# Cross-attention by groups of eight heads: float32 scores and values on small tiles of TensorE instead of split parts stacked on the full array

### What is the reference?

```python
# x: (32, 64, 512), ctx_768: (32, 512, 384), all float32, 16 heads of 32
def xattn(x, context, mask, Wq, Wk, Wv, Wo):
    q, k, v = heads(x @ Wq), heads(context @ Wk), heads(context @ Wv)
    scores = einsum('bhid,bhjd->bhij', q, k) * 32 ** -0.5
    scores = where(mask, scores, -max)
    out = einsum('bhij,bhjd->bhid', softmax(scores), v)
    return merge(out) @ Wo
x = x + xattn(layernorm(x), ctx_768, mask, Wq, Wk, Wv, Wo)
x = x + attn(layernorm(x), ...)      # self-attention, 64 queries, causal, rotary
x = x + ffn(layernorm(x), ...)       # top half of the tokens, routed
```

### What does the change do?

Four slots become a group: eight heads of one batch, so 64 groups of the same 256 score blocks. A score block is made by two float32 products on tiles of 32 rows by 64 columns of TensorE; the eight products of a group lie on the eight different tiles. K, V and the transposed probabilities stay float32, without high and low parts, and the values are float32 products on tiles of 128 rows by 32 columns, 32 products a group. The products that make K and V, the transposes and the output projection stay as they were, as split parts. The moves of K and of the queries by DMA, the zeroed rows, the low part of the transposed probabilities and the adding of output parts are gone; ScalarE no longer copies from the K and V banks, VectorE copies them once. The order within a group is new, and so is the end of the stage: the weights of self-attention are loaded a tile earlier, and its first projections stand between the transposes of the last group. The diff is cut to its added lines where a function was replaced as a whole.

```diff
+        LATER = 3 * 4 * DT * D
+        m = Map(nc, kk_at)
+        ctx_a = m("ctx_a", [P, 2, CT, SK], F32R)
+        assert m.at <= kk_at + LATER
+        m = Map(nc, kk_at + LATER)
+        KT_sb = m("K", [P, DT, SK], F32)
+        V_sb = m("V", [P, 2, KT, D], F32)
+        prob = m("prob", [P, 4, SK], F32)
+        PT = m("PT", [P, 4, KT, P], F32)
+        OT_h, OT_l = m("OT_h", [P, DT, BPG, SQ], F32R), m("OT_l", [P, DT, BPG, SQ], F32R)
         PT_end = m.at
-        OT_h, OT_l = m("OT_h", [P, DT, BPG, SQ], F32R), m("OT_l", [P, DT, BPG, SQ], F32R)
+        ctx_b = m("ctx_b", [P, 2, CT, SK], F32R)
+        assert PT_end >= end1, (PT_end, end1)
+        mbias = m("mbias", [P, BPG, SK], F32)
+        mask8 = m("mask8", [P, BPG, SK], U8)
...
-        S_bank, KV_bank, T_bank, PV_bank, Wo_bank = bank[0:2], bank[2:4], bank[4:6], bank[6:8], bank[6]
+        T_bank, PV_bank, KV_bank, S_bank, Wo_bank = bank[0], bank[1], bank[2:4], bank[4:8], bank[4]
...
+        def item_of(q, m):
+            b, a = q // HALVES % BPG, q % HALVES
+            t = 2 + m % 2 if a == 0 else m % 2
+            return "KKVV"[m], t, b if a == 0 else 1 - b
+        def item_place(q, m):
+            kind, t, par = item_of(q, m)
+            return KT_sb[:, t, :] if kind == "K" else V_sb[:, par, t, :]
+        def pe_item(pe, g, q, m, parts=range(CT)):
+            kind, t, par = item_of(q, m)
+            i = GPT * g + q
+            y = ctx_b if par else ctx_a
+            if 0 in parts:
+                if q % HALVES and m == 0:
+                    pe.wait_ge(s_cx, 2 * (BPG * g + q // HALVES + 2))
+                if not (isinstance(i, int) and i < 0 and m < 2):
+                    pe.wait_ge(s_KVe, 4 * i + 3 + m)
+            for c in parts:
+                if kind == "K":
+                    ops = [(w[:, c, t * P:(t + 1) * P], y[:, e, c, :]) for w, e in ((wk_h, 0), (wk_l, 0), (wk_h, 1))]
                 else:
+                    ops = [(y[:, e, c, t * P:(t + 1) * P], w[:, c, :]) for w, e in ((wv_h, 0), (wv_l, 0), (wv_h, 1))]
+                for n, (stat, mov) in enumerate(ops):
+                    ins = pe.matmul(KV_bank[m % 2], stat, mov, start=(c == 0 and n == 0),
+                                    stop=(c == CT - 1 and n == PRODUCTS - 1))
+            if CT - 1 in parts:
+                ins.then_inc(s_KV, 1)
+        def pe_scores(pe, g, q, first):
+            i, b, a = GPT * g + q, q // HALVES, q % HALVES
+            if a == 0:
+                pe.wait_ge(s_qb, BPG * g + b + 1)
+            pe.wait_ge(s_KVe, 4 * i + 2)
+            if not (first and q == 0):
+                pe.wait_ge(s_mx, 4 * i)
+            if q == 1 and not first:
+                pe.wait_ge(s_x1, g + 1)
+            for c in range(2):
+                for r in range(4):
+                    rows = slice(r * HD, (r + 1) * HD)
+                    ins = pe.matmul(S_bank[r][c * SQ:(c + 1) * SQ, :], q_b[rows, b, 2 * a + c, :],
+                                    KT_sb[rows, 2 * a + c, :], start=True, stop=True, tile_position=(r * HD, c * SQ))
+            ins.then_inc(s_S, 1)
+        def pe_values(pe, g, q, first, place=PV_bank):
+            i, z = GPT * g + q, (q - 1) % GPT
+            b, a = z // HALVES, z % HALVES
+            pe.wait_ge(s_Pt, 4 * i)
+            if a == 0:
+                pe.wait_ge(s_KVe, 4 * i + 4)
+            if not (first and q == 1):
+                pe.wait_ge(s_Ol, i - 1)
+            for c in range(2):
                 for kt in range(KT):
+                    for r in range(4):
+                        h = (2 * a + c) * P + r * HD
+                        ins = pe.matmul(place[r * HD:(r + 1) * HD, c * SQ:(c + 1) * SQ], V_sb[:, b, kt, h:h + HD],
+                                        PT[:, r, kt, c * SQ:(c + 1) * SQ], start=(kt == 0), stop=(kt == KT - 1),
+                                        tile_position=(0, r * HD))
+            ins.then_inc(s_PV, 1)
+        def pe_turn(pe, g, q, r, first=False):
+            i = GPT * g + q
+            pe.wait_ge(s_pn, 4 * i + r + 1)
+            if not (first and q == 0 and r == 0):
+                pe.wait_ge(s_Pt, 4 * i + r)
+            for kt in range(KT):
+                ins = pe.transpose(T_bank[:, kt * P:(kt + 1) * P], prob[:, r, kt * P:(kt + 1) * P], ident[:])
+            ins.then_inc(s_T, 1)
+        def pe_outputs(pe, g, place=Wo_bank):
+            pe.wait_ge(s_Ol, GPT * g)
+            pe.wait_ge(s_mx, 4 * GPT * g + 1 if place is Wo_bank else 4 * GPT * g)
+            for n in range(DT):
+                for i, (o, w) in enumerate(((OT_h, wo_h), (OT_l, wo_h), (OT_h, wo_l))):
+                    ins = pe.matmul(place, o[:, n, :, :].rearrange("p a b -> p (a b)"), w[:, n, :],
+                                    start=(n == 0 and i == 0), stop=(n == DT - 1 and i == PRODUCTS - 1))
+            ins.then_inc(s_Wo, 1)
+        def pe_group(pe, g, q, first=False, fill=None):
+            pe_scores(pe, g, q, first)
+            if not (first and q == 0):
+                pe_values(pe, g, q, first)
+            pe_item(pe, g, q, 0)
+            if fill:
+                fill()
+            pe_item(pe, g, q, 1)
+            pe_turn(pe, g, q, 0, first)
+            if q == 0 and not first:
+                pe_outputs(pe, g)
+            pe_item(pe, g, q, 2, (0, 1))
+            pe_turn(pe, g, q, 1)
+            pe_item(pe, g, q, 2, (2,))
+            pe_item(pe, g, q, 3, (0,))
+            pe_turn(pe, g, q, 2)
+            pe_item(pe, g, q, 3, (1, 2))
+            pe_turn(pe, g, q, 3)
+        def act_exp(act, g, q, r):
+            s = 4 * (GPT * g + q) + r
+            act.wait_ge(s_mx, s + 1)
+            act.activation(prob[:, r, :], prob[:, r, :], ACT.Exp, bias=nmx[:, r:r + 1], scale=-1.0,
+                           accum_out=rsum[:, r:r + 1]).then_inc(s_ex, 1)
+        def act_norm(act, g, q, r):
+            s = 4 * (GPT * g + q) + r
+            act.wait_ge(s_ri, s + 1)
+            act.activation(prob[:, r, :], prob[:, r, :], ACT.Copy, scale=rinv[:, r:r + 1]).then_inc(s_pn, 1)
+        def act_turn(act, g, q, r, first=False):
+            i = GPT * g + q
+            act.wait_ge(s_T, 4 * i + r + 1)
+            if r == 0 and not (first and q == 0):
+                act.wait_ge(s_PV, i)
+            act.activation(PT[:, r, :, :].rearrange("p k n -> p (k n)"), T_bank, ACT.Copy).then_inc(s_Pt, 1)
+        def outputs_part(x, q):
+            z = (q - 1) % GPT
+            b, a = z // HALVES, z % HALVES
+            return x[:, 2 * a:2 * a + 2, b, :]
+        def act_outputs(act, g, q, first=False, place=PV_bank):
+            i = GPT * g + q
+            act.wait_ge(s_PV, i)
+            if q == 1 and not first:
+                act.wait_ge(s_Wo, g)
+            act.activation(outputs_part(OT_h, q), place[:, 0:2 * SQ].rearrange("p (c n) -> p c n", c=2),
+                           ACT.Copy).then_inc(s_Oh, 1)
+        def act_group(act, g, q, first=False, fill=None):
+            act_exp(act, g, q, 0)
+            act_exp(act, g, q, 1)
+            if not (first and q == 0):
+                act_outputs(act, g, q, first)
+            act_norm(act, g, q, 0)
+            act_exp(act, g, q, 2)
+            act_norm(act, g, q, 1)
+            if fill:
+                fill()
+            act_exp(act, g, q, 3)
+            act_turn(act, g, q, 0, first)
+            act_norm(act, g, q, 2)
+            act_turn(act, g, q, 1)
+            act_norm(act, g, q, 3)
+            act_turn(act, g, q, 2)
+            act_turn(act, g, q, 3)
+        def dve_max(dve, g, q, r):
+            i, b = GPT * g + q, q // HALVES
+            if r == 0:
+                dve.wait_ge(s_S, i + 1)
+                if q % HALVES == 0:
+                    dve.wait_ge(s_mb, BPG * g + b + 1)
+                settle(dve)
+            dve.tensor_tensor_reduce(prob[:, r, :], S_bank[r], mbias[:, b, :], 1.0,
+                                     3.0e38, ALU.add, ALU.min, nmx[:, r:r + 1]).then_inc(s_mx, 1)
+        def dve_inverse(dve, g, q, r):
+            dve.wait_ge(s_ex, 4 * (GPT * g + q) + r + 1)
+            dve.reciprocal(rinv[:, r:r + 1], rsum[:, r:r + 1]).then_inc(s_ri, 1)
+        def dve_outputs(dve, g, q, place=PV_bank):
+            dve.wait_ge(s_Oh, GPT * g + q)
+            dve.tensor_tensor(outputs_part(OT_l, q), place[:, 0:2 * SQ].rearrange("p (c n) -> p c n", c=2),
+                              outputs_part(OT_h, q).bitcast(F32), ALU.subtract).then_inc(s_Ol, 1)
+        def dve_item(dve, g, q, m):
+            dve.wait_ge(s_KV, 4 * (GPT * g + q) + 5 + m)
+            dve.tensor_copy(item_place(q, m), KV_bank[m % 2]).then_inc(s_KVe, 1)
+        def dve_add(dve, g, place=Wo_bank):
+            dve.wait_ge(s_Wo, g)
+            dve.wait_ge(s_xr, g * 16)
+            dve.tensor_tensor(tok[:, bass.ds(g - 1, 1), :], place.rearrange("p (a n) -> p a n", a=1),
+                              xres[:], ALU.add).then_inc(s_x1, 1)
+        def dve_group(dve, g, q, first=False, fill=None):
```

(188 more changed lines are left out.)

260 lines of the change are left out of this document (45 added, 215 removed).

### What does the profiler show before the change?

How to read it: one execution, slowest core, us unless ns; L and a number is a source line. 1 busy time by engine, 2 the same in 40 slices (tenths; PEclk the granted TensorE clock), 3 DMA queues, 4 the chain that set the end, 5 groups by cost and what they waited for, 6 DMA issues and landing times.

```text
span 1507.7 us, 30588 instructions
## 1 busy us (share of the span) xinstructions
PE 1460.5 (97%) x8760; PEld 1214.7 (81%) x8760; DVE 1035.8 (69%) x2490; ACT 1050.2 (70%) x2228; POOL 760.0 (50%) x878
## 2 busy tenths in 40 slices
PE   7999999999999999999999999968999998899998
PEld 6788888888888888888888888857888887788786
DVE  4267777777777777777777777776888889842323
ACT  5488888888888888888888888884444547543231
POOL 7655555564465455456555554434343334356342
PEclk9999999999999999999999999999999999999999
DMA  6154444444445444444544444350000001122241
GB/s 232 46 151 110 107 132 105 111 114 124 110 101 134 111 108 108 130 103 108 136 109 108 121 110 110 91 163 1 1 2 3 1 1 57 57 70 98 84 140 56
DMA packets 90543, 141.83 MB, mean 94 GB/s; under 512 B 14448, under 2 KB 26992, under 8 KB 90480
## 3 DMA queue, kind: packets, MB, share of 16 engines
q1 hardware_dynamic: 90048, 140.21, 34.6%
q10 hardware_dynamic: 432, 0.79, 0.1%
HBM read 61.25 MB, written 4.19 MB: 43 GB/s over the span
## 4 chain that ended last, share of the span: by engine, by line
PE 50%; DVE 24%; issue 11%; ACT 9%; ACTq 1%; POOL 1%; DVEq 0%; POOLq 0%
PE psum L237 11%; PE psum L994 8%; DVE PT L410 6%; DVE o_main L406 6%; PE psum L1885 6%; PE psum L1856 5%; ACT k_hi L300 3%; PE psum L266 3%; DVE V_hl L304 3%; DVE k_lo L304 3%; PE psum L1009 3%; ACT V_hl L300 3%; PE psum L290 2%; PE psum L254 2%; PE psum L276 2%
## 5 line engine op out<-in xcount | busy, mean ns | idle before, releaser
L343 ACT ACTIVATE prob<-prob,rinv 128x512 f32<-128x512 f32 x256 | 185.5, 724 | 108.9 <-DVE rinv L415 108.8
L390 DVE CUSTOM_DVE_ANT_0 prob<-psum,mbias 128x512 f32<-128x512 f32 x256 | 176.3, 689 | 73.4 <-PE psum L254 60.0
L337 ACT ACTIVATE prob<-prob,nmx 128x512 f32<-128x512 f32 x256 | 185.4, 724 | 6.4
L290 PE MATMUL psum<-PT,V_hl 128*128 128x256 f32 x1024 | 185.2, 303 | 0.8 <-DVE PT L410 0.8
L410 DVE TENSOR_TENSOR PT<-psum,PT 128x512 fp32r<-128x512 f32 x256 | 177.0, 691 | 10.5 <-ACT PT L322 2.6
L276 PEld LDWEIGHTS psum<-ident,prob 128*128 128x128 f32 x1024 | 127.0, 140 | 46.0 <-ACT prob L343 12.8
L276 PE MATMUL psum<-ident,prob 128*128 128x128 f32 x1024 | 153.4, 272 | 10.0 <-ACT prob L343 10.0
L510 POOL CAST qz_h<-tok 32x128 fp32r (+1 forms) x256 | 73.3, 286 | 177.5 <-PE psum L254 124.3
L237 PE MATMUL psum<-ctx_h,wk_h 128*128 128x512 f32 x384 | 151.8, 395 | 1.7 <-DVE k_lo L304 1.7
L406 DVE TENSOR_REDUCE o_main<-psum 32x64 f32<-32x128 f32 x512 | 143.6, 280 | 12.8 <-PE psum L290 0.8
L237 PE MATMUL psum<-ctx_h,wk_l 128*128 128x512 f32 x384 | 152.1, 396 | 0.0
(11 more groups left out here) (230 smaller groups left out, 3502.6 us busy)
## 6 DMA issues: line engine op xcount, KB each, us to landing
KK<-k_hi SPq DMA_DIRECT2D x256, 128.0 KB, 2.3
KK<-k_lo SPq DMA_DIRECT2D x256, 128.0 KB, 2.3
ctx_r<-in_ctx SPq DMA_DIRECT2D x32, 768.0 KB, 4.9
w_r<-in_L_ffn_W SPq DMA_DIRECT2D x64, 256.0 KB, 2.7
qz_h<-qz_h SPq DMA_DIRECT2D x128, 64.0 KB, 2.4
xres<-in_x SPq DMA_DIRECT2D x16, 256.0 KB, 2.7
out<-tok SPq DMA_DIRECT2D x13, 256.0 KB, 3.3
tok<-in_x SPq DMA_DIRECT2D x3, 1024.0 KB, 12.6
```

Source lines behind the costliest of these rows:

```text
L290: ins = pe.matmul(PV_bank[x % 2][:, 0:2 * P], V_hl[:, x % SPT // PAIRS, kt, x % PAIRS, :, :].rearrange("p a b -> p (a b)"), PT[:, x % 4, k ...
L337: act.activation(prob[:, j % 2, :], prob[:, j % 2, :], ACT.Exp, bias=nmx[:, c], scale=-1.0, accum_out=rsum[:, c]).then_inc(s_ex, 1)
L343: act.activation(prob[:, j % 2, :], prob[:, j % 2, :], ACT.Copy, scale=rinv[:, c]).then_inc(s_pn, 1)
L390: dve.tensor_tensor_reduce(prob[:, j % 2, :], S_bank[j % 2][:], mbias[:, j // PAIRS, :], 1.0, 3.0e38, ALU.add, ALU.min, nmx[:, c]).then_in ...
```

### How long did it take before?

| what | value |
|---|---|
| median of 3 runs | 1506.38 us (1505.74 to 1509.44) |
| the profiled execution, its own time | 1509.44 us |
| its span in the profile | 1507.7 us |
| busy: TensorE, weight load, VectorE, ScalarE, GpSimd | 97%, 81%, 69%, 70%, 50% |
| granted TensorE clock, mean | 0.994 |
| ScalarE 128x512: exponential, division, copies of transposed probabilities | 724, 724, 593 ns each |
| VectorE 128x512: mask and maximum, low part of probabilities, low part of K or V | 689, 691, 690 or 691 ns each |
| VectorE output sum 32x64, ScalarE low output 32x64 (two of each in a slot) | 280 ns, 216 ns |

### Faster or slower?

Run time went down by 7.5%.

The changed kernel takes 1393.95 us (median of 4 runs, 1393.38 to 1395.59), against 1506.43 us for the kernel before, run beside it: a ratio of 0.9252, 95% interval 0.9236 to 0.9268, 112 us less. The span of the profiled execution went from 1507.7 to 1392.5 us, 115.2 us less. Self-attention's first scores (the small tiles of which the earlier trace rows shows a later set) start at 1032.55 us before and at 917.74 us after, 114.8 us earlier. So nearly all that was won lies in cross-attention, its end included.

The account below looks back on a forecast made before the run. TensorE was taken to bound cross-attention: 1.2 us less a group, 75 us over 64 groups, and some 9 us at the stage's end, together 84 us, gave 1422 us. The range was 1385 to 1475 us, faster with 0.87.

Parts of the forecast that it names:

- TensorE is the limit, before and after: Cross-attention: TensorE instructions follow one another without idle time, 3.43 us a slot; ScalarE then needs 8.2 us, less than TensorE.
- a lesser danger: Cross-attention transposes: waits from their single bank would cost less than column tiles failing to overlap; no size given.
- The values cost some 1.0 us a group if column tiles overlap: Cross-attention values: 64 instructions of 64 columns cycling over four tiles, some 1.0 us if column tiles run side by side.
- The scores cost 0.9 to 1.7 us a group, 1.4 taken: Cross-attention scores: 16 instructions of 512 columns on eight tiles, 0.9 us all at once, 1.7 four at once.
- Changes of form cost five times 0.1 us a group: Cross-attention on TensorE: five more changes of form in each group, some 0.1 us each.
- The sum of a group: Cross-attention, four slots: 12.5 us against 13.7 before, 1.2 us less, 75 us over 64 groups.
- 9 us at the end of the stage: End of cross-attention: TensorE idled 9.4 us of 60 at clock 0.91; filling it with projections gives some 9 us.
- Relief of ScalarE and VectorE gives nothing by itself: Cross-attention: both lose copies and subtractions, but ScalarE needs less time than TensorE, so no gain from that alone.
- The strongest way to a slower kernel: Cross-attention: column tiles do not overlap, values 3.4 us, group 15.2 us, about 1590 us; any slower outcome had chance 0.11.

### Why was the prediction right in its cause and range, and which terms it sized wrongly?

The main cause of the outcome is that TensorE, which sets the pace of cross-attention, does the scores and the values of four slots in 2.08 us (1.05 + 1.03) where it needed 4.1 us. Over 64 groups that is 127 us less, of which new gaps between products take back 31. It can do so because small float32 products on different tiles of the array run at the same time. With the value products all sent to one column tile the kernel took 1561.1 us, 52 us more than the kernel before on the same chip; with the scores on four tiles instead of eight it took 1445.86 us, 52 us more than the changed kernel. The time came out 28 us below the 1422 us forecast, inside the range and 9 us from its lower end: the cause was right, and the saving was forecast too small.

- *TensorE is the limit, before and after.* Right. Before, the products of a slot follow one another without idle time; after the change TensorE sat idle 0.5 us in all before its transposes, so the single bank for them, named as a lesser danger, cost next to nothing.
- *The values cost some 1.0 us a group if column tiles overlap.* Right: 1.03 us against 2.24 us before (0.56 a slot), 1.2 us less a group, 77 us over 64 groups.
- *The scores cost 0.9 to 1.7 us a group, 1.4 taken.* The direction was right and the term was sized too large: they took 1.05 us, change of form included, as all eight tiles worked at once. Before they took 1.83 us (0.46 a slot). That is 0.78 us less a group, or 50 us, where 1.4 us would have given 0.43 us a group, or 28 us.
- *Changes of form cost five times 0.1 us a group.* About right in sum. A group has 0.3 us more than before in the products for K and V (36 of them in 8.65 us, 8.34 before), as the distance from the first to the second behind each set of transposes is 0.31 us and behind the values 0.33, where it is 0.23 elsewhere. Another 0.17 us lie between the last transposes and the scores.
- *The sum of a group.* 12.5 us were forecast and 12.32 measured; four slots before took 13.82 us, where one slot with products for V was taken for all (3.43 us, four 13.7), and a slot with products for K takes 0.05 more. The saving is 1.5 us a group, 96 us over 64 groups, where 1.2 and 75 had been forecast.
- *9 us at the end of the stage.* Sized too small, and read from a window that did not fit the end. By the first scores of self-attention the kernel is 114.8 us earlier, so 19 us lie outside the groups. Some 6 of them are not at the end: two batches (four groups and one output projection) take 52.01 us instead of 58.40, which is 102 us over all 32 batches, where the groups alone make 96. Why the output projection adds 0.4 us less than before each time was not looked into, and the prediction had no term for it. That leaves 13 us for the end. With the last group's transposes put back together and the projections behind them, the kernel took 1401.01 us, so 5 to 7 us of the 13 are those of the order of issue. The other 6 to 8 were not taken apart by a run, and the earlier loading of the weights can have its part in them. The traces show what may hold them. Before, TensorE waited 12.2 us up to self-attention's first scores, 10.0 of them for ScalarE's divisions in seven slots without products for K and V, and the twelve products of the next projection followed one another at 0.43 us instead of 0.23, in a stretch whose granted clock was 0.64. After the change one wait of 2.2 us is left there, and a clock of 0.83 over ten microseconds. The forecast started from 9.4 us of idle time in a window of 60 us. 3.7 of them lie behind those scores and are still there after the change, while 6.0 us of waits lay ahead of the window and were not counted. That 9 us came as near to 13 as it did is in part luck.
- *Relief of ScalarE and VectorE gives nothing by itself.* Not contradicted, but too short. Before, TensorE was busy 878.75 of 880 us in the middle of the stage, so it had next to no waits to give back; no run gave the kernel before the relief alone. The comparison of ScalarE's summed work with TensorE's is no measure of the room left after the change, though. With every copy of transposed probabilities and of K and V done twice the kernel took 1460.37 us, 66 us more, while ScalarE was busy 568 of 770 us. With the VectorE copies alone done twice it took 1397.32 us. So it is ScalarE's copy, which stands between two uses of the one bank for transposes and ahead of the values; VectorE's is nearly free.
- *The strongest way to a slower kernel: column tiles that do not overlap, 1590 us.* The condition was the right one to fear. It did not hold here; brought about for the values alone, it cost 167 us.

The Trainium skill, page "TensorEngine Tiling (Array Packing)", section "Key Properties", says that tiles operate independently, and that different tiles can execute their weight loads and products in parallel. The trace agrees: eight score instructions are under way at once, and 64 value instructions last 1.10 us on four column tiles and 3.76 us on one. Different tiles were not enough by themselves, as issued tile after tile the same 64 last 2.41 us. The same section says that a change of tiling mode drains the engine; the trace shows 0.53 us from the start of the last transposes to the scores, where a split product follows transposes after 0.36 us. Whether the 0.17 us more are a drain the trace does not tell.

### What carries over to other kernels?

Where one head fills only 32 rows or 32 columns of the array, as here, plain float32 products on small tiles can beat split parts padded to the full array: count instructions times their distance on one tile, divide by the tiles that work at once, and issue in turn over the tiles, since the same products issued tile after tile cost 83 us more here. When the limiting engine gets faster, look next at what stands between two uses of a single buffer, not at the sum of an engine's work: 0.6 us more a block on such a way cost 66 us while VectorE took 177 us more work for 3 us. Independent products belong into the waits of a last round (5 to 7 us here); without them the granted clock fell to half as well, and what followed the waits ran slower. And set the edges of a window by the same event in both kernels before you count its idle time as something to win.

### What did the runs show of the hardware?

- Order of issue matters on tiles: 64 value instructions took 1.10 us in turn over four column tiles, 2.41 us with eight in a row on each tile, and 3.76 us on one tile. The eight score products, of two instructions each, ran all at once (16 instructions in 1.11 us) with both instructions of a product on one tile. Why the one order overlaps fully and the other in part stays open.
- A value instruction of 64 columns (two make one float32 product) followed the next at 16 ns over four tiles and at 56 ns on one.
- With the last group's transposes one behind another and nothing between them, TensorE waited 2.31 us, ran one set of transposes and waited again for 1.94 us. In this second wait the granted clock fell from 1.00 to 0.50, the lower level of 1.2 GHz, and it stayed there until 909 us; four transposes then took 1.09 us instead of 0.60.
